# A two-layer sign convolution on pairs of images, with the layer 1 bits in three parts and the band rows stored by group

**Profile.** One profiled execution on the slowest core, in us unless ns is written; L12 is line 12 of the kernel. 1 busy time (PEld: TensorE's weight loads), 2 busy tenths in 40 slices (PEclk: granted clock), 3 DMA queues, 4 the chain that ended last, 5 costly groups with the idle time before them and its releaser, 6 DMA issues.

```text
span 250.2 us, 8514 instructions; the slowest of 8 cores (242.2 to 250.2 us)
## 1 busy us (share of the span) xinstructions
PE 191.5 (77%) x3287; PEld 188.6 (75%) x3287; DVE 170.3 (68%) x210; ACT 152.9 (61%) x313; POOL 14.9 (6%) x74
## 2 busy tenths in 40 slices
PE   7558949970003975989896987996978999999981
PEld 7558949970003975989895987995978999999980
DVE  3215957950005647698885795897767999999992
ACT  0638935710008529598875695796866899997520
POOL 4000000000000000000000000000000000000000
PEclk9758977996555696899998897999979999999998
DMA  5899970000599999999999999999998444554474
GB/s 120 179 201 228 246 194 17 17 17 14 109 235 192 206 296 354 261 257 355 315 296 386 326 307 351 283 373 325 296 313 285 131 134 131 181 185 155 134 238 153
DMA packets 10598, 55.00 MB, mean 220 GB/s; under 512 B 3278, under 2 KB 3726, under 8 KB 9102
## 3 DMA queue, kind: packets, MB, share of 16 engines
q1 hardware_dynamic: 10558, 54.45, 74.7%
HBM read 28.13 MB, written 26.31 MB: 218 GB/s over the span
## 4 chain that ended last, share of the span: by engine, by line
PE 53%; DMA 31%; issue 7%; SPq 5%; ACT 1%; DVE 1%; POOLq 0%; ACTq 0%; POOL 0%; DVEq 0%
PE slots L475 49%; DMA band_rows<-tap_rows 22%; DMA blocks<-x 9%; PE slots L455 3%; SPq L230 2%; SPq L210 1%; DVE blocks L421 1%; ACT unread L327 1%; DMA taps<-k 1%; ACT compared L341 0%; SPq L258 0%; SPq L252 0%; SPq L218 0%; SPq L207 0%; DVE tap_rows L373 0%
## 5 line engine op out<-in xcount | busy, mean ns | idle before, releaser
L475 PE MATMUL slots<-signs,bands 112*128 112x112 bf16 (+1 forms) x3072 | 179.3, 221 | 17.9 <-issue 14.9
L475 PEld LDWEIGHTS slots<-signs,bands 112*128 112x128 fp8e4 (+1 forms) x3072 | 173.2, 104 | 19.4 <-issue 19.3
L316 ACT ACTIVATE unread<-blocks 112x896 bf16<-112x896 f32 x64 | 60.2, 941 | 31.6 <-DMA blocks<-x 31.6
L421 DVE TENSOR_TENSOR blocks<-blocks,slots 112x896 f32<-112x896 f32 (+1 forms) x66 | 69.2, 1052 | 9.6 <-PE slots L475 9.4
L415 DVE SCALAR_TENSOR_TENSOR signs<-slots,blocks 112x896 bf16<-112x896 f32 x64 | 73.7, 1152 | 1.1 <-PE slots L455 1.0
L327 ACT ACTIVATE unread<-slots 112x896 bf16<-112x896 f32 x64 | 58.4, 913 | 21.2 <-PE slots L475 14.0
L403 DVE TENSOR_SCALAR signs<-compared 112x896 bf16<-112x896 bf16 x26 | 10.3, 397 | 35.4 <-ACT compared L341 28.8
L455 PE MATMUL slots<-pair_sums,averager 112*112 112x3 f32 x60 | 10.0, 237 | 29.0 <-POOL pair_sums L298 28.2
L407 DVE TENSOR_SCALAR signs<-blocks,means 112x896 bf16<-112x896 f32 x34 | 23.3, 686 | 12.5 <-ACT means L333 11.9
L455 PEld LDWEIGHTS slots<-pair_sums,averager 112*112 112x112 f32 x60 | 8.8, 188 | 29.4 <-issue 29.4
L341 ACT ACTIVATE compared<-blocks,means 112x896 bf16<-112x896 f32 x26 | 26.8, 1030 | 0.0
(11 more groups left out here) (20 smaller groups left out, 8.5 us busy)
## 6 DMA issues: line engine op xcount, KB each, us to landing
out<-blocks SPq DMA_DIRECT2D x30, 784.0 KB, 13.2
blocks<-x SPq DMA_DIRECT2D x13, 1568.0 KB, 15.9
blocks<-x SPq DMA_DIRECT2D x12, 392.0 KB, 7.7
bands<-band_rows SPq DMA_DIRECT2D x8, 222.5 KB
out<-blocks SPq DMA_DIRECT2D x2, 392.0 KB, 3.6
out<-blocks SPq DMA_DIRECT2D x4, 196.0 KB, 3.1
bands<-band_rows SPq DMA_DIRECT2D x8, 74.6 KB
band_rows<-tap_rows SPq DMA_DIRECT2D x2, 213.2 KB
```

Of the source, the lines that this page charges most:

```text
L316: nc.scalar.activation(unread[0][:, i % RING, :, :], item(i), ACT.Copy, accum_out=image_sum(i)).then_inc(image_sum_ready, 1)
L421: nc.vector.tensor_tensor(item(i)[:, channels, :], item(i)[:, channels, :], slot(i)[:, channels, :], ALU.subtract).then_inc(added, 1)
L475: last = nc.tensor.matmul(slots[:, i % SLOTS, c, 0:W], bands[layer][:, at:at + M], signs[layer][:, i % RING, c, dx:dx + W], start=(layer = ...
```

**Starting point.**

| what | value |
|---|---|
| time, median of 3 runs | 257.97 us (253.83 to 258.66) |
| profiled execution, span of the slowest core | 250.2 us (cores 242.2 to 250.2) |
| busy: PE, VectorE, ScalarE, GpSimd | 191.5, 170.3, 152.9, 14.9 us |
| DMA | 55.00 MB, mean 220 GB/s; 3278 of 10598 packets under 512 B |
| chain that ended last | PE 53%, DMA 31%, issue 7% |
| ScalarE: sum of an image, of conv0, sign; 112x896 | 941, 913, 1030 ns |
| GpSimd memset, 17x1824 bf16 | 1612 ns |

**Task.**

```python
def ste_sign(x): return where(x >= 0, 1, -1)

def conv(x, kernel):            # 3x3, depthwise, SAME
    return conv_general_dilated(ste_sign(x), ste_sign(kernel), (1, 1), 'SAME',
                                feature_group_count=C, dimension_numbers=('NHWC', 'HWIO', 'NHWC'))

def gn(v, G=32, eps=1e-5):      # 32 groups of 8 channels, per image
    g = v.reshape(B, H, W, G, C // G)
    m, s = mean(g, axis=(1, 2, 4)), var(g, axis=(1, 2, 4))
    return (g - m) / sqrt(s + eps)

x = x + conv(gn(x), L0_conv_kernel)     # x: 16 x 112 x 112 x 256, f32
x = x + conv(gn(x), L1_conv_kernel)
```

**Change tried.** Items are handled in pairs of images: one matmul covers 224 columns, and two PSUM slots hold a pair each. Band rows are built on 28 partitions by VectorE, and stored and loaded once per group of 8 channels; the bands of two groups are held. GpSimd and ScalarE together make layer 0's signs from the third pair on; VectorE makes those of the first two pairs. VectorE makes the layer 1 bits in parts of 2, 2 and 4 channels, and adds in halves. TensorE brings the means behind the first quarter of the next conv0, and multiplies zeros in some waits. The core of the diff:

```diff
-BLOCK = 4
-BLOCKS = ITEMS // BLOCK
-BUFFERS = 7
-SLOTS = 4
-SLOT_PITCH = 128
-WARM_UP = (45, 12, 22)
+PAIR = 2
+PAIRS = ITEMS // PAIR
+BUFFERS = 15
+FETCHED = 8
+SLOTS = 2
+SLOT_PITCH = 256
+BIT_PARTS = (range(0, 2), range(2, 4), range(4, 8))
+BANK_CHANNELS = 512 // SLOT_PITCH
+LEAD = 4
+WARM_UP = (34, 9, 5, 5, 7)
+LAST_WARM_UP = 4
...
+        def place_taps(g):
+            row = rows[:, M:M + GROUP_BANDS].rearrange("r (l c d t) -> r l c d t", l=LAYERS, d=TAPS, t=PITCH)
+            for dy in range(TAPS):
+                nc.vector.tensor_scalar(row[:, :, :, :, TAPS - 1 - dy],
+                                        row_taps[:, g, :, :, dy, :].rearrange("r c l d -> r l c d"),
+                                        -4.0, None, ALU.mult, saturate=False).then_inc(taps_placed, 1)
...
-            def store_rows(layer, c0, c1, signal):
-                sp.dma_start(
-                    band_rows[layer * COPIES:(layer + 1) * COPIES, M + c0 * BAND_ROW:M + c1 * BAND_ROW].rearrange(
-                        "r (c t) -> c r t", c=c1 - c0),
-                    tap_rows[c0:c1, layer * BAND_ROW:(layer + 1) * BAND_ROW].unsqueeze(1).broadcast_to(
-                        [c1 - c0, COPIES, BAND_ROW])).then_inc(signal, DMA)
+            def store_rows(g):
+                sp.wait_ge(taps_placed, TAPS * (g + 1))
+                sp.dma_start(band_rows[:, g, :], rows[:, :].bitcast(BYTE)).then_inc(rows_stored, DMA)
...
+            load(0)
+            store_rows(0)
+            load(1)
             sp.wait_ge(sum_rows_ready, 3)
+            load_sums(sp, 0)
+            sp.wait_ge(constants_set, GAPS)
+            sp.wait_ge(rows_stored, DMA)
+            load_bands(sp, 0, FIRST_BANDS, REGION - 1, layer1_loaded)
+            for p in range(2, FETCHED):
+                load(p)
+            for p in range(PAIRS):
+                if halved(p):
+                    for half in range(HALVES):
+                        sp.wait_ge(added, HALVES * p + half + 1)
+                        store(p, channels_of(half))
+                else:
+                    sp.wait_ge(added, HALVES * (p + 1))
+                    store(p, slice(0, GROUP))
+                if p + FETCHED < PAIRS:
+                    load(p + FETCHED)
+                g = p // GROUP_PAIRS + 1
+                if g < GROUPS and p % GROUP_PAIRS == STORE_ROWS_PAIR:
+                    store_rows(g)
+                if g < GROUPS and p % GROUP_PAIRS == LOAD_BANDS_PAIR:
+                    sp.wait_ge(rows_stored, DMA * (g + 1))
+                    if g >= BAND_RING:
+                        sp.wait_ge(conv1_ready, HALVES * GROUP_PAIRS * (g - 1))
+                    load_bands(sp, g, 0, REGION - 1, bands_loaded[g])
+                    load_sums(sp, g)
...
+            def clip0(i):
+                nc.gpsimd.tensor_scalar(sign_of(0, i, slice(0, GROUP)), (compared if i % PAIR else steep)[:, :, :],
+                                        0.0, -1.0, ALU.min, ALU.max).then_inc(sign0_ready, 1)
+            def total(p):
+                pool.wait_ge(conv_sum_ready, PAIR * (p + 1))
+                if p >= SUMS:
+                    pool.wait_ge(means_ready, p - SUMS + 1)
+                nc.gpsimd.tensor_tensor(pair_sums[:, p % SUMS, 0:PAIR], image_sums(p), conv_sums[:, p % SUMS, :],
+                                        ALU.add).then_inc(totals_ready, 1)
+            total(0)
+            for p in range(PAIRS - 1):
+                if p + SLOTS < PAIRS:
+                    even, odd = (p + SLOTS) * PAIR, (p + SLOTS) * PAIR + 1
+                    pool.wait_ge(means_taken, p + 1)
+                    if p:
+                        pool.wait_ge(sign0_ready, PAIR * p)
+                    nc.gpsimd.tensor_scalar(steep[:, :, :], item(even), minus_mean0(even), STEEP,
+                                            ALU.add, ALU.mult).then_inc(steep_ready, 1)
+                    pool.wait_ge(conv0_ready, p + 1)
+                    pool.wait_ge(steep_ready, p + 1)
+                    clip0(even)
+                    pool.wait_ge(compared_ready, p + 1)
+                    clip0(odd)
+                total(p + 1)
...
+            for p in range(PAIRS):
+                for j in range(PAIR):
+                    sum_conv(p * PAIR + j)
+                end = min(summed + 2 * PAIR, (p + 1 + LEAD) * PAIR, ITEMS)
+                for i in range(summed, end):
+                    sum_image(i)
                 summed = end
+                if p + SLOTS < PAIRS:
+                    compare((p + SLOTS) * PAIR + 1)
...
+            def take_means(p):
+                dve.wait_ge(means_ready, p + 1)
+                if p + SLOTS < PAIRS:
+                    nc.vector.tensor_copy(means[:, p % SLOTS, :], means1_and_carried(p)).then_inc(means_taken, 1)
                 else:
+                    nc.vector.tensor_copy(means[:, p % SLOTS, 0:PAIR], means1(p)).then_inc(means_taken, 1)
+            def bit1(p, part):
+                if p >= RING:
+                    dve.wait_ge(conv1_ready, HALVES * (p - RING + 1))
+                channels = slice(part.start, part.stop)
+                for i in range(p * PAIR, (p + 1) * PAIR):
+                    nc.vector.scalar_tensor_tensor(sign_of(1, i, channels), slot_of(i)[:, channels, :], minus_mean1(i),
+                                                   item(i)[:, channels, :], ALU.subtract, ALU.is_le).then_inc(sign1_ready, 1)
+            def add(p, half):
+                dve.wait_ge(conv1_ready, HALVES * p + half + 1)
+                channels = channels_of(half)
+                where = pair(p)[:, channels, :, :]
+                taken = slots[0:H, p % SLOTS, channels, 0:PAIR * W].rearrange("h c (j w) -> h c j w", j=PAIR)
+                nc.vector.tensor_tensor(where, where, taken, ALU.subtract).then_inc(added, 1)
+            for i in range(SLOTS * PAIR):
+                sign0(i)
+            for p in range(PAIRS):
+                take_means(p)
+                dve.wait_ge(means_taken, p + 1)
+                for part in BIT_PARTS:
+                    bit1(p, part)
+                if p == PAIRS - 1:
+                    add(p - 1, HALVES - 1)
+                for half in range(HALVES - 1 if p == PAIRS - 2 else HALVES):
+                    add(p, half)
+                g = p // GROUP_PAIRS + 1
+                if g < GROUPS and p % GROUP_PAIRS == PLACE_PAIR:
+                    dve.wait_ge(row_taps_signed, 2)
+                    dve.wait_ge(rows_stored, DMA * g)
+                    place_taps(g)
...
+            def keep_warm(slot, count):
+                for _ in range(count):
+                    nc.tensor.matmul(slots[:, slot, 0:BANK_CHANNELS, 0:PAIR * W], idle[:, 0:M],
+                                     idle[:, 0:BANK_CHANNELS * PAIR * W].rearrange("h (c w) -> h c w", c=BANK_CHANNELS),
+                                     start=False, stop=True, skip_group_check=True)
...
+            def bring_means(p):
+                pe.wait_ge(totals_ready, p + 1)
+                if p + SLOTS < PAIRS:
+                    pe.wait_ge(image_sum_ready, (p + SLOTS + 1) * PAIR)
+                    where, what = means1_and_carried(p), pair_sums[:, p % SUMS, :]
                 else:
+                    where, what = means1(p), pair_sums[:, p % SUMS, 0:PAIR]
...
+            def conv(layer, p, half, channels=None):
+                g = p // GROUP_PAIRS
+                channels = channels or range(half * HALF, (half + 1) * HALF)
+                if layer == 1:
+                    parts = [count for count, part in enumerate(BIT_PARTS) if part.start in channels]
+                    pe.wait_ge(sign1_ready, (len(BIT_PARTS) * p + parts[0] + 1) * PAIR)
+                elif p < SLOTS:
+                    pe.wait_ge(first_sign0_ready, (p + 1) * PAIR)
+                else:
+                    pe.wait_ge(sign0_ready, (p - SLOTS + 1) * PAIR)
+                    pe.wait_ge(added, HALVES * (p - SLOTS) + half + 1)
+                if p == 0 and half == 0:
+                    pe.wait_ge(constants_set, CONSTANTS)
+                    if layer == 1:
+                        pe.wait_ge(layer1_loaded, H // COPIES * DMA)
+                if layer == 0 and p % GROUP_PAIRS == 0 and half == 0:
+                    pe.wait_ge(bands_loaded[g], (H // COPIES + LAYERS) * DMA)
+                for c in channels:
+                    if layer == 1 and c > channels.start and c in [part.start for part in BIT_PARTS]:
+                        pe.wait_ge(sign1_ready, (len(BIT_PARTS) * p + parts[1] + 1) * PAIR)
                     for dx in range(TAPS):
+                        at = ((layer * GROUP + c) * TAPS + dx) * PITCH
                         last = nc.tensor.matmul(
+                            slots[:, p % SLOTS, c, 0:PAIR * W], bands[:, g % BAND_RING, at:at + M],
+                            signs[layer][:, p % RING, c, :, dx:dx + W],
+                            start=(layer == 0 and c % BANK_CHANNELS == 0 and dx == 0),
```

(157 more changed lines are left out.)

292 lines of the change are left out of this document (95 added, 197 removed).

**Forecast.** The prediction took the kernel to be bound by its start, a slow small-packet transfer. It summed 17 us ahead, 173 us for 32 pairs and 4 us behind to a 194 us span, hence 199 us, range 187 to 215 us.

**Effect.** New time over old: 0.840, so faster.

| | before | after |
|---|---|---|
| time, median | 257.5 us (253.83 to 258.66, 4 runs) | 212.12 us (211.91 to 213.0, 4 runs) |
| profiled execution, slowest core | 250.2 us | 210.2 us (cores 207.5 to 210.2) |
| busy: PE, VectorE, ScalarE, GpSimd | 191.5, 170.3, 152.9, 14.9 us | 182.2, 164.3, 153.2, 96.7 us |

The ratio is 0.840, with an interval of 0.833 to 0.847: clearly faster. It is taken over fast executions alone, without those in which the cores of a die run slower, and so is not the quotient of the two medians (0.824). By the ratio, the 257.97 us known ahead of the prediction become 216.7 us, just above the range of 187 to 215 us; the kernel's own median, 212.12 us, lies inside it.

What follows compares the result with a forecast made beforehand.

Steps and rivals of the forecast that it cites:

- the 17 us until the first bits: Start of the changed kernel: about 17 us stand ahead of the pairs, until the first bits.
- the 5.4 us a pair: Pace of the changed kernel: 5.4 us taken, with engines close together and two PSUM slots; 32 times that is 173 us.
- The change removes that start: Start: band rows built by VectorE on 28 partitions, stored once per group in long rows; images flow from a few microseconds on.
- a transfer in small packets: Start of the kernel before: the chain sits 47.23 us on the transfer spreading the tap rows in DRAM.
- some 45 us of starvation: Start of the kernel before: convolutions run out of images behind that transfer; the change removes some 45 us.
- the middle of the kernel: Kernel before, 120 to 150 us: DMA engines full at 328 GB/s, with every compute engine waiting at times.
- VectorE's work: Per pair: six bit instructions 2.6 us, two halves of add 2.0 to 2.2, copy of means 0.2; about 5.0 us.
- 0.13 us for what an instruction takes beyond its elements: VectorE's bit instructions: about 0.13 us each beyond 1.03 ns an element.
- GpSimd's 2.9 us: GpSimd's work per pair, at the memset's 0.88 ns an element: about 2.9 us.
- Behind the last add: End of the changed kernel: about 4 us behind the pairs, in a span of 194 us.
- The 5 us: The median before lies some 5 us above its profiled execution, hence 199 us from a span of 194 us.
- The way to a slower end: Two slots fail to hide a pair's chain: 7.5 us a pair, 240 + 21 us, about 264 us; slower has chance 0.02.

**Why the prediction was right in direction and too low.**

The forecast failed in two terms of its sum: the 17 us until the first bits were 23.8 us, and the 5.4 us a pair, with 0.4 us in it for waits between engines, were 5.62 us, so that the stretch of pairs took 181.9 us and not 173.

**The main cause of the gain, about 41 us by the ratio, is two things of about equal size.** The kernel before stored the band rows of 23 channels in a transfer that kept some 1.4 of 16 DMA engines busy, and its loads queued behind it. And its TensorE ran 3072 convolution matmuls, whose instruction packets came late while the DMA engines were full, so that it stopped in mid-convolution. The first was measured by building and storing those rows on 28 partitions in the kernel before: 231.1 us in place of 251.6 us, a ratio of 0.921. The second was measured by splitting the pair matmuls of the changed kernel again, with nothing else changed: 233.9 us in place of 212.1 us, and 212.1 / 233.9 = 0.907. Multiplied, 0.921 x 0.907 = 0.835, beside the 0.840 of the whole change. The two are priced in this order; with the first alone TensorE's stops grew from 14.9 to 23.3 us.

**"The change removes that start": right, and its mechanism is now narrower.** The prediction named a transfer in small packets, and some 45 us of starvation that go with it. TensorE's longest stand was 24.0 us, and building the rows on 28 partitions alone gave back 20.5 us. With the packets still 339 bytes but 16 rows in place of 23, the issue of the two stores fell from 28.75 us to 1.05 us and the time to 0.944 of before. So the number of rows, not the size of the packets, was most of it (0.056 of 0.079). The Trainium skill, "DMA: Bandwidth & Descriptors", section "Why a DMA increments its semaphore by 16 and not by 1", says that a transfer uses the largest number of engines up to 16 that divides the slowest dimension on both of its sides; that is 1 for 23 rows and 16 for 16 rows. The traces agree nearly: with 23 rows the DMA engines were busy at 8.5% of 16 from 46 to 64 us, that is 1.4 engines, with never more than two packets at a time; with 16 rows up to 16 packets of the store ran at once.

**Not in the sum as a cause: the halved instruction stream.** The prediction put the middle of the kernel before down to full DMA engines, and priced the pairs by columns and engine work. It took the new pace from that work, so the gain entered its total without its reason: that part of the total is luck. The pace is no gain by itself: undisturbed, the kernel before took 2.57 us an image, 5.14 us for two (11 images from 211.25 to 239.54 us), and the changed kernel takes 5.62 us. What it gains is that nothing stops it. By columns alone the pairs are worth 0.05 us a pair, 1.6 us in all. What they are worth is TensorE's stops: splitting them brought back 15.2 us of stands with no engine to wait for, up to 4.6 us long, four of the seven followed by matmuls at a lower granted clock (0.50 to 0.65 over 4 us). The changed kernel has none such. Packets of the instruction queue fell from 27 to 14 in the whole run; the stands of the kernel before lie whole multiples of some 122 matmuls apart, what one packet holds there, and each ended 1.3 to 1.6 us after a packet did. The Trainium skill, "Runtime: NRT & Kernel Launch", section "Instruction fetch mechanics", describes a refill in blocks of 16 KiB whose cost is mostly hidden; the packets of these traces have that size (0.43 MB in 26), but here the cost was not hidden. It depends on the load of the DMA engines: from 210 to 240 us of the kernel before, with the engines at 0.49, five packets came and TensorE did not stop. When three quarters of most stores were left out of the kernel with split matmuls, its stands fell from 15.2 to 7.5 us; why some remained with the engines at 0.66 is open.

**Mis-sized: the start.** Predicted 17 us until the first bits, measured 23.8 us, 6.8 us more. It did not say what the 17 us were made of, so which part was short stays open; the trace shows what stands ahead of the bits. The first convolution starts at 14.93 us, behind the bands; in TensorE's order that of the second pair follows, until 21.4 us; and the first means carry along the sums of the third pair, whose load is issued at 12.6 us, behind the bands, and whose first sum starts at 20.93 us. For these sums the means wait until 23.05 us, 1.7 us at the most. Issuing that load ahead of the bands did not help: the bands then came later, conv0 began at 19.75 us in place of 14.93 us, and the kernel took 217.2 us.

**Mis-sized: the pace.** Predicted 5.4 us a pair; measured 5.62 us, 6.8 and 6.6 us for the first two pairs, and 181.9 us from the first bits (23.76 us) to the end of the last add (205.67 us) where 173 us were forecast: 8.9 us more. VectorE's work was right (5.0 us forecast, 5.03 us measured), though 0.13 us for what an instruction takes beyond its elements is read low: the two sizes of the add before, 1080 and 617 ns, give 0.15 us. GpSimd's 2.9 us were close (1.01 + 0.95 + 0.95 + 0.20 = 3.1 us). Too small was the allowance for waits between the engines: 0.59 us, not 0.4. A part of it is the order of the bits: with parts of 4, 2 and 2 in place of 2, 2 and 4 VectorE's wait of 0.58 us ahead of the last add went, and the kernel took 205.95 us. The rest came back through TensorE's order of conv0 and conv1.

**Mis-sized, smaller: the two ends.** Behind the last add stand 4.5 us, not 4; and the time lies 1.9 us above the profiled execution's span, not 5. Together, 6.8 + 8.9 + 0.5 - 3.1 = 13.1 us, from 199 to 212.1 us. The 5 us were a misreading as well: the median before, 257.97 us, lies 7.8 us above its span of 250.2 us.

**The way to a slower end did not come.** Two slots of PSUM hide most of the chain: a pair takes 5.62 us, not 7.5. (Its 264 us do not add up either: 240 + 21 is 261.) And the zeros in TensorE's gaps, a part of the change, are worth nothing that can be measured: without them the kernel took 212.4 us.

**What to carry to other kernels.**

Look for a transfer whose issue holds the queue (28.75 us here) while the DMA share is that of one or two engines of 16 (8.5% here), and try another number of rows before larger pieces. When an engine stops in the middle of a run of instructions, with no engine to wait for, while the DMA engines are full, count the instructions: one matmul over two images did in half of them the same work, for 22 us. And where a wait sits in a loop over two engines, look for the second loop ahead of pricing the first: 0.58 us of wait gave back some 0.2 us a pair.

**What the runs showed of the hardware.**

- TensorE can stand for instruction packets while the DMA engines are full of data: 15.2 us with 26 packets of 16 KiB in the run, none with 14; and none over 30 us with five packets and the engines at 0.49.
- After a stand of 2.9 us the granted clock was 0.65 for the next 4 us, so a stand can cost more than its length; behind one of 2.4 us it stayed at 1.00.
- Two stores of 213 KB with 23 rows each went out in pieces of 339 bytes, one every 24 ns, and took 47 us from issue until the loads of the bands could start, at 68.2 us; built as 28 rows, these loads started at 38.0 us, and in the same pieces but 16 rows at 44.6 us.
- A GpSimd operation on 112x896 took 1012 ns from f32 and about 950 ns from bf16, beside VectorE at work.
